# Self-attention of a decoder layer: another order of the steps on four engines and on the DMA queue

## The chip, the cores and the metric

The kernel runs on one core of a Trainium2 chip. The metric is the device time of one execution in microseconds (us), as the median of several runs. The core has the engines TensorE (PE; its weight loads are shown apart as PEld), VectorE (DVE), ScalarE (ACT), GpSimd (POOL) and SyncE (SP), which here issues all DMAs. Each engine works through its own list of instructions in order, and the lists meet only at semaphores.

## The reference

A post-norm decoder layer on x of shape (64, 256, 256): 64 batches of 256 tokens with 256 features.

```python
x = _layernorm(x + _L0_attn_ref(x, ...))             # 16 heads of 16, window |i-j|<=32 plus 4 global tokens
x = _layernorm(x + _L0_xattn_ref(x, ctx_1024, ...))  # cross attention over 120 keys
x = _layernorm(x + _L0_ffn_ref(x, ...))              # 256 -> 1024 -> 256, fake-quantised, exact gelu
```

The change touches the first line alone. In it:

```python
q = proj(Wq, bq); k = proj(Wk, bk); v = proj(Wv, bv)
scores = jnp.einsum('bhsd,bhtd->bhst', q, k) * SCALE
scores = jnp.where(mask[None, None], scores, -jnp.inf)
attn = jax.nn.softmax(scores, axis=-1)
out = jnp.einsum('bhst,bhtd->bhsd', attn, v)
return jnp.einsum('bsd,ed->bse', out.transpose(0, 2, 1, 3).reshape(B, S, HIDDEN), Wo) + bo
```

## The kernel before

The three sublayers run one after the other, each with its own loop. Self-attention is a software pipeline over the 64 batches, written by `run_thirds`: in one round each engine calls `step(ahead, new, front, attend, end)`, and these five are five consecutive batches at five stages. The middle rounds are a hardware loop of three rounds each (`Fori`, L88), the first and last ones are written out. What a stage does, and the words for it in the orders:

- `ahead`: SP loads the transposed input xT (L242).
- `new`: PE projects q and k, each in two halves of 128 rows (words `q0 q1 k0 k1`, L335) and later v (`v`, L343). So that a bf16 product keeps fp32 accuracy, q and k are split in three bf16 parts. The first part is made by ACT per half (same words, `part0`, L447), DVE makes what is left (`rest`, L487), ACT the second part (`p2q`, `p2k`, `part1`, L452), POOL the third (`p3q`, `p3k`, `part2`, L289). SP then stacks the parts in rows of `qst` and `kst` with DMAs of 130 KB: 3 of the first part, 2 of the second, 1 of the third, for q and then for k, 12 in all (`stack`, L236).
- `front`: PE makes the 14 units of masked scores (`s`, L350 and L354), and DVE takes their row maxima (`s`, L503). The first `s` waits for all 12 stacking DMAs of its batch. POOL splits the negated maxima (`neg`, L309 to L315), PE transposes them (`nm`, L416), ACT copies them (L470) and SP puts them as three more rows into `qst` (L262).
- `attend`: PE makes the same scores the other way round with the maximum already subtracted (`e`, L376), and its first one waits for those three rows; ACT takes the exponential (`e`, L458), POOL clears what lies outside the window for 10 of the 14 units (`m`, L298 and L302), and PE multiplies by v in four groups (`pv`, L395; group g waits until the first 5, 8, 10 and 14 units are ready). POOL adds the output bias to the residual input (`resid`, L284), which SP has loaded (L245).
- `end`: DVE turns the products (`ta`, `tb`, L510 and L513), divides by the row sums (`norm`, L516 and L520) and turns again (`t2`, L527), PE applies the output weights (`wo`, L428), DVE adds the residual and takes the statistics (`y`, L534 to L543), ACT starts the square root (`ln`), DVE finishes it and scales (`xo`, L548 to L555), SP stores (L258).

The order of these words within a round is one string for each engine (`SELF_PE` and so on, L103 to L106); each engine plays its own. SP's order is that of the code in its `step`. The scores use two PSUM banks in turn, so unit u+2 waits for DVE's maxima of unit u; q and k use two others, so `k0` on PE waits for DVE's `q0`, and `k1` for `q1`.

Of the kernel before, what the change touches and what calls it, by code (L numbers as in the profile page):

```python
# [12 lines left out]
P = 128  # L13
# [30 lines left out]
def lone_wait(engine, passed, count, *waits):  # L44


    waits = [(s, v if isinstance(v, int) else engine.to_reg(engine.snap(v))) for s, v in waits if s is not None]
    if not all(isinstance(v, int) for _, v in waits):
        engine.wait_ge(passed, count)
    for s, v in waits:  # L50
        wait(engine, s, v)
# [48 lines left out]

ON_POOL = (0, 1, 2, 3, 4, 5, 6, 8, 10, 11)

SELF_PE = """s q0 s s q1 e s e s e k0 e s e s k1 s s e wo e e pv e s s e e pv s e s pv s e e v nm pv"""  # L103
SELF_ACT = """q0 e e e q1 e e k0 p2q k1 e e e e p2k e e e ln e e nm"""
SELF_DVE = """s tb s q0 s norm s s q1 s s t2 s s k0 y k1 s s ta s s s xo v"""
SELF_POOL = """resid m m m m m p3q m m m p3k m m neg"""  # L106


def numbered(plan):
# [15 lines left out]
def self_attention(nc, nb, d, heads, xT_in, x_in, weights, x_out, ident_f, ident_b, mask0, mask1, mask2):  # L125
    wqk, wv, wo, bqk, bv, bo = weights
# [6 lines left out]
    units = len(E_ORDER)  # L133
    with ExitStack() as ctx:
# [16 lines left out]
        xb = [sb(f"xb{i}", [P, qt, d]) for i in range(3)]  # L151
# [5 lines left out]
        v = [sb(f"v{i}", [P, qt, heads, dh + 1]) for i in range(3)]  # L157
# [16 lines left out]
        xo = [sb(f"xo{i}", [P, qt, d]) for i in range(3)]  # L174
# [4 lines left out]
        ready = sem("constants_loaded")  # L179
# [3 lines left out]
        xb_loaded = [sem(f"xb_loaded{i}") for i in range(3)]  # L183
        stacked = [[sem(f"{'qk'[i]}_stacked{j}") for j in range(3)] for i in range(2)]
        nm_loaded = [sem(f"nm_loaded{i}") for i in range(3)]
        x_stored = [sem(f"x_stored{i}") for i in range(3)]
# [3 lines left out]
        st_done = sem("st_done")  # L190
# [3 lines left out]
        p1_ready = sem("p1_ready")  # L194
        r1_ready = sem("r1_ready")
        p2_ready = sem("p2_ready")
        p3_ready = sem("p3_ready")
# [11 lines left out]
        y_ready = sem("y_ready")  # L209
# [6 lines left out]
        xo_ready = sem("xo_ready")  # L216

        n_const = 16 * 6
# [4 lines left out]
        @block.sync  # L223
        def _(sp):
            sp.dma_start(w_qk[:], wqk.rearrange("b k p r -> p b k r")).then_inc(ready, 16)
            sp.dma_start(b_qk[:], bqk).then_inc(ready, 16)
            sp.dma_start(w_v[:], wv.rearrange("(k p) e -> p k e", p=P)).then_inc(ready, 16)
            sp.dma_start(b_v[:], bv.partition_broadcast(P)).then_inc(ready, 16)
            sp.dma_start(w_o[:], wo.rearrange("(k p) e -> p k e", p=P)).then_inc(ready, 16)
            sp.dma_start(b_o[:], bo.partition_broadcast(P)).then_inc(ready, 16)  # L230

            def stack(b, i, p):

                for slot in (Q_PARTS, K_PARTS)[i][p]:
                    to = (qst, kst)[i][b.slot][slot * dh:(slot + 1) * dh, :, :].rearrange("e (h b) c -> e h (b c)", b=2)
                    sp.dma_start(to, part[i][p][:].rearrange("r b c -> r (b c)")).then_inc(stacked[i][b.slot], 16)  # L236

            def step(ahead, new, front, attend, end):
                if ahead is not None:
                    a = ahead  # L240
                    lone_wait(sp, ready, n_const, (v_done, a.count(1, -2)))
                    sp.dma_start(xT[a.slot][:], xT_in[a.n].rearrange("k p c -> p k c")).then_inc(xT_loaded[a.slot], 16)  # L242
                if attend is not None:
                    lone_wait(sp, ready, n_const, (y_ready, attend.count(1, -2)))
                    sp.dma_start(xb[attend.slot][:], x_in[attend.n].rearrange("(t p) e -> p t e", p=P)).then_inc(xb_loaded[attend.slot], 16)  # L245
                if new is not None:
                    b = new
                    for i in range(2):
                        lone_wait(sp, ready, n_const, (p1_ready, b.count(4, 2 * i + 2)), (st_done, b.count(units, -2 * units)))
                        stack(b, i, 0)  # L250
                        lone_wait(sp, ready, n_const, (p2_ready, b.count(2, i + 1)))
                        stack(b, i, 1)
                        lone_wait(sp, ready, n_const, (p3_ready, b.count(2, i + 1)))
                        stack(b, i, 2)
                if end is not None:
                    o = end
                    lone_wait(sp, ready, n_const, (xo_ready, o.count(2, 2)))
                    sp.dma_start(x_out[o.n].rearrange("(t p) e -> p t e", p=P), xo[o.slot][:]).then_inc(x_stored[o.slot], 16)  # L258
                if front is not None:
                    f = front  # L260
                    lone_wait(sp, ready, n_const, (nmT_ready, f.count(1, 1)))
                    sp.dma_start(qst[f.slot][srows:srows + 3, :, :],  # L262
                                 nmT[:]).then_inc(nm_loaded[f.slot], 16)

            run_thirds(sp, nb, step, -3)
            for i in range(3):
                sp.wait_ge(x_stored[i], 16 * ((nb - i + 2) // 3))
# [1297 lines left out]
```

## Time and profile before

| | us |
|---|---|
| median of 3 runs | 3126.82 |
| lowest and highest | 3124.9, 3129.56 |
| profiled execution, its time | 3132.34 |
| its span, first to last instruction | 3130.6 |
| PE busy | 2787.5 (89%) |
| DVE busy | 2478.2 (79%) |
| ACT busy | 1720.1 (55%) |
| POOL busy | 1335.0 (43%) |

The profiled execution took 1.7 us more than its span, and 5.5 us more than the median. The granted TensorE clock has a mean of 0.966 over the span. Self-attention fills about the first 1460 us. Busy shares are means over three sublayers; for the change only the rounds of self-attention matter, and they repeat about every 21.6 us.

### The profile page before, as it was taken

How to read it: one execution, taken by the hardware profiler on the slowest of the kernel's cores; microseconds unless marked ns; L12 is line 12 of the kernel's file. 1: busy time of each engine (PE TensorE's matmuls, PEld its weight loads, DVE VectorE, ACT ScalarE, POOL GpSimd, SP SyncE). 2: the span in 40 equal slices, each digit the busy share in tenths (PEclk: the TensorE clock that was granted, in tenths of full speed). 3: DMA queues.
4: the chain of work that ended last, by engine and by line, in shares of the span. 5: the costliest groups of instructions: out<-in, count | busy, mean ns of one | idle time of the engine just before them, and what ended most of it. 6: DMA issues, size and time to landing. Idle time of an engine off the chain costs nothing. (4 is left out here: it accounts for less than half of the span.)

```text
span 3130.6 us, 77290 instructions
## 1 busy us (share of the span) xinstructions
PE 2787.5 (89%) x21650; PEld 1950.6 (62%) x21714; DVE 2478.2 (79%) x5422; ACT 1720.1 (55%) x3331; POOL 1335.0 (43%) x2306
## 2 busy tenths in 40 slices
PE   4999999999999999995788888888884899899998
PEld 3666666666666666663566666665662344788887
DVE  2787787877877778784799999999996788577776
ACT  2454454544545445452577767777762688444444
POOL 4666665666656666563222223222220444112111
PEclk8999999999999999997899999999996899999999
DMA  5666767767667676662777778778772687555554
GB/s 85 112 112 111 112 111 112 111 111 112 111 110 111 111 111 109 113 107 60 131 154 151 153 153 153 151 154 155 151 145 64 238 305 295 195 188 181 201 185 144
DMA packets 377425, 444.53 MB, mean 142 GB/s; under 512 B 87440, under 2 KB 303632, under 8 KB 377360
## 3 DMA queue, kind: packets, MB, share of 16 engines
q1 hardware_dynamic: 377360, 443.73, 66.6%
q8 instruction: 33, 0.54, 0.1%
q14 instruction: 32, 0.26, 0.0%
HBM read 146.81 MB, written 117.44 MB: 84 GB/s over the span
## 5 line engine op out<-in xcount | busy, mean ns | idle before, releaser
L458 ACT ACTIVATE probs<-bank 128x512 f32<-128x512 f32 (+2 forms) x896 | 488.6, 569 | 418.1 <-PE bank L376 412.8
L503 DVE TENSOR_REDUCE negmax<-bank 128x2 f32<-128x512 f32 (+2 forms) x896 | 553.5, 645 | 154.4 <-PE bank L354 152.2
L1430 PE MATMUL bank_f<-w2q,hq 128*128 128x256 f32 x2048 | 443.7, 380 | 6.9 <-ACT hq L1445 6.9
L1430 PEld LDWEIGHTS bank_f<-w2q,hq 128*128 128x128 f32 x2048 | 390.1, 191 | 60.4 <-ACT hq L1445 7.2
L354 PE MATMUL bank<-kst,qst 96*128 96x256 bf16 (+1 forms) x2048 | 333.1, 253 | 58.0 <-DMA kst<-part2k 52.6
L302 POOL TENSOR_SCALAR_AFFINE_SELECT probs<-probs 124x438 f32<-124x438 f32 (+1 forms) x640 | 347.6, 543 | 78.5
L350 PE MATMUL bank<-mask,ident_b 128*128 128x512 bf16 (+2 forms) x832 | 307.1, 369 | 34.5 <-DVE negmax L503 16.5
L376 PE MATMUL bank<-qst,kst 99*128 99x256 bf16 (+1 forms) x2048 | 317.2, 254 | 3.6 <-DMA qst<-nmT 2.6
L986 DVE TENSOR_REDUCE negmax<-bank 128x4 f32<-128x480 f32 x512 | 311.8, 650 | 9.8 <-PE bank L802 8.8
L932 ACT ACTIVATE probs<-bank 120x512 f32<-120x512 f32 x512 | 284.1, 593 | 50.6 <-PE bank L813 47.0
L335 PE MATMUL bank<-xT,w_qk 128*128 128x260 f32 x1024 | 272.3, 389 | 23.3 <-DVE bank L479 23.1
L298 POOL TENSOR_SCALAR_AFFINE_SELECT probs<-probs 124x182 f32<-124x182 f32 (+1 forms) x640 | 256.4, 401 | 26.4 <-ACT probs L458 25.9
L354 PEld LDWEIGHTS bank<-kst,qst 96*128 96x128 bf16 x2048 | 193.2, 98 | 119.2 <-issue 2.5
L802 PE MATMUL bank<-kst,qst 96*128 96x120 bf16 x2048 | 189.5, 223 | 85.3 <-DMA qst<-part2q 70.7
L284 POOL TENSOR_TENSOR xb<-xb,b_o 128x512 f32<-128x512 f32 x64 | 82.7, 1292 | 397.6 <-DMA xb<-in_x 397.6
L1338 PE MATMUL bank_f<-xh,w1i 128*128 128x512 bf16 x1024 | 223.6, 382 | 26.2 <-POOL xh L1306 26.2
L395 PE MATMUL bank<-probs,v 128*17 128x256 f32 (+1 forms) x4096 | 231.6, 344 | 6.2 <-POOL probs L302 4.8
L1414 POOL TENSOR_TENSOR xr<-xr,b 128x1024 f32<-128x1024 f32 x32 | 79.5, 2485 | 359.4 <-DMA xr<-x_scratch 359.4
L376 PEld LDWEIGHTS bank<-qst,kst 99*128 99x128 bf16 x2048 | 179.7, 98 | 78.9 <-ACT probs L458 20.1
L802 PEld LDWEIGHTS bank<-kst,qst 96*128 96x128 bf16 x2048 | 134.9, 101 | 143.1 <-issue 68.2
L813 PE MATMUL bank<-qst,kst 99*120 99x256 bf16 x1024 | 200.8, 290 | 2.9 <-ACT probs L932 2.7
L335 PEld LDWEIGHTS bank<-xT,w_qk 128*128 128x128 f32 x1024 | 176.0, 192 | 42.8 <-issue 23.0
(170 smaller groups left out, 5233.1 us busy)
## 6 DMA issues: line engine op xcount, KB each, us to landing
hidden_scratch<-hid SPq DMA_DIRECT2D x96, 512.0 KB, 2.7
back<-hidden_scratch SPq DMA_DIRECT2D x96, 512.0 KB, 5.2
x_scratch<-xo SPq DMA_DIRECT2D x128, 256.0 KB, 2.2
qst<-part0q SPq DMA_DIRECT2D x192, 130.0 KB, 3.9
kst<-part0k SPq DMA_DIRECT2D x192, 130.0 KB, 4.4
qst<-part0q SPq DMA_DIRECT2D x192, 128.0 KB, 3.8
xT<-in_xT SPq DMA_DIRECT2D x64, 260.0 KB, 2.8
qst<-part1q SPq DMA_DIRECT2D x128, 130.0 KB, 4.4
```

What stands on the lines that cost most here:

```text
L298: nc.gpsimd.affine_select(out=pr[:, :, after:cols], in_=pr[:, :, after:cols], compare_op=ALU.is_ge, fill=0.0, base=token + HALF - after, p ...
L302: nc.gpsimd.affine_select(out=pr[:, :, 4:upto], in_=pr[:, :, 4:upto], compare_op=ALU.is_ge, fill=0.0, base=4 + HALF - token, pattern=[[0, ...
L335: last = nc.tensor.matmul(f_bank[i % 2][:, 0:wide], w_qk[:, i, k, :], xT[b.slot][:, k, :], start=(k == 0), stop=(k == dk - 1))
L350: nc.tensor.matmul(bank[:, 0:nh * cols], ident_b[:], (mask0, mask1)[t][:, 0:nh, :], start=True, stop=False, skip_group_check=True)
L354: last = nc.tensor.matmul(bank[:, i * cols:(i + 1) * cols], still[0:srows, j, t * P:(t + 1) * P], moving[0:srows, j, wide - cols:wide], st ...
L376: last = nc.tensor.matmul(e_bank[e % 2][:, i * cols:(i + 1) * cols], kst[b.slot][0:srows + 3, j, key0[t]:key0[t] + P], qst[b.slot][0:srows ...
L458: nc.scalar.activation(probs[u][:], e_bank[i % 2][:, 0:nh * cols], ACT.Exp, scale=float(dh) ** -0.5).then_inc(probs_ready, 1)
L503: nc.vector.tensor_reduce(negmax[:, t, h0:h0 + nh], s_bank[i % 2][:, 0:nh * cols].rearrange("p (h k) -> p h k", k=cols), AX.X, ALU.max, ne ...
L802: last = nc.tensor.matmul(s_bank[u % 2][:, at:at + skv], qst[b.slot][0:srows, 2 * u + i, t * P:(t + 1) * P], kst[b.slot][0:srows, 2 * u + ...
L932: nc.scalar.activation(probs[i][0:skv, :], e_bank[i % 2][0:skv, :], ACT.Exp, scale=float(dh) ** -0.5).then_inc(probs_ready, 1)
L986: nc.vector.tensor_reduce(negmax[:, 2 * i:2 * i + 2, :].rearrange("p h t -> p (h t)"), s_bank[i % 2][:, 0:4 * skv].rearrange("p (a k) -> p ...
L1430: last = nc.tensor.matmul(banks[2 + c.parity][:, t * d:(t + 1) * d], hq[j % 2][:, i, t * P:(t + 1) * P], w2q[:, 2 * j + i, :], start=(j + ...
```

## The change

It moves steps and changes none of them: every instruction keeps its size and its count, and so does every DMA. Five things change places.

- On PE `q0` and `q1` follow each other after two `s`; `k0` and `k1` come one `s` and one `e` earlier; `v` moves in front of `e`, `pv`, `nm`, `pv`.
- On ACT `q1` comes after one `e`, `k1` in front of `p2q`, and `p2k` after 7 `e` where it was after 9.
- On DVE `tb` opens the round, `norm` comes in front of `q0`, `k0` and `k1` follow `t2`, and `y` follows the tenth `s`.
- On POOL `resid` moves from the first place to the last, and `p3q` comes after 4 `m` where it was after 5.
- On SP the load of xb comes ahead of that of xT, and the maxima's rows (`nmT`) go ahead of the store of the batch at its end.

```diff
-SELF_PE = """s q0 s s q1 e s e s e k0 e s e s k1 s s e wo e e pv e s s e e pv s e s pv s e e v nm pv"""
+SELF_PE = """s s q0 q1 s e s e k0 e s e s k1 s e s e wo e s s e e pv s e e s pv e s e s v e pv nm pv"""
...
             def step(ahead, new, front, attend, end):
+                if attend is not None:
+                    t = attend
+                    lone_wait(sp, ready, n_const, (y_ready, t.count(1, -2)))
+                    sp.dma_start(xb[t.slot][:], x_in[t.n].rearrange("(t p) e -> p t e", p=P)).then_inc(xb_loaded[t.slot], 16)
                 if ahead is not None:
                     a = ahead
                     lone_wait(sp, ready, n_const, (v_done, a.count(1, -2)))
                     sp.dma_start(xT[a.slot][:], xT_in[a.n].rearrange("k p c -> p k c")).then_inc(xT_loaded[a.slot], 16)
-                if attend is not None:
...
-                if end is not None:
-                    o = end
-                    lone_wait(sp, ready, n_const, (xo_ready, o.count(2, 2)))
-                    sp.dma_start(x_out[o.n].rearrange("(t p) e -> p t e", p=P), xo[o.slot][:]).then_inc(x_stored[o.slot], 16)
                 if front is not None:
                     f = front
                     lone_wait(sp, ready, n_const, (nmT_ready, f.count(1, 1)))
                     sp.dma_start(qst[f.slot][srows:srows + 3, :, :],
                                  nmT[:]).then_inc(nm_loaded[f.slot], 16)
+                if end is not None:
+                    o = end
+                    lone_wait(sp, ready, n_const, (xo_ready, o.count(2, 2)))
+                    sp.dma_start(x_out[o.n].rearrange("(t p) e -> p t e", p=P), xo[o.slot][:]).then_inc(x_stored[o.slot], 16)
```

The loop over `i in range(2)` around `stack` is written out in the new text with the same calls in the same order.

ACT, from the start of a round, before (`part0q` is `q0` and `q1`, `part0k` is `k0` and `k1`, `part1q` is `p2q`, `probs` is `e`):

```order
L447 ACTIVATE part0q<-bank_0,b_qk 128x260
L458 ACTIVATE probs_0<-bank_0 128x512 x2
L458 ACTIVATE probs_0<-bank_0 128x492
L447 ACTIVATE part0q<-bank_0,b_qk 128x260
L458 ACTIVATE probs_0<-bank_0 128x512
L458 ACTIVATE probs_0<-bank_0 128x492
L447 ACTIVATE part0k<-bank_0,b_qk 128x260
L452 ACTIVATE part1q<-restq 128x520
L447 ACTIVATE part0k<-bank_0,b_qk 128x260
```

and the same stretch of the changed kernel:

```order
L453 ACTIVATE part0q<-bank_0,b_qk 128x260
L464 ACTIVATE probs_0<-bank_0 128x512
L453 ACTIVATE part0q<-bank_0,b_qk 128x260
L464 ACTIVATE probs_0<-bank_0 128x512
L464 ACTIVATE probs_0<-bank_0 128x492
L453 ACTIVATE part0k<-bank_0,b_qk 128x260
L464 ACTIVATE probs_0<-bank_0 128x512
L453 ACTIVATE part0k<-bank_0,b_qk 128x260
L458 ACTIVATE part1q<-restq 128x520
```

The second half of q stands behind one exponential now and stood behind three; `part1q` stands behind both halves of k, and behind one exponential less.

DVE, from the start of a round, before (`negmax` is `s`, `restq` is `q0` and `q1`):

```order
L503 TENSOR_REDUCE negmax<-bank_0 128x2
L513 STREAM_TRANSPOSE o_turn<-bank_0 128x512
L503 TENSOR_REDUCE negmax<-bank_0 128x2
L487 SCALAR_TENSOR_TENSOR restq<-bank_0,b_qk,part0q 128x260
L503 TENSOR_REDUCE negmax<-bank_0 128x2
L516 RECIPROCAL rsum<-o_turn 128x32
L520 TENSOR_TENSOR o_norm<-o_turn,rsum 128x2x8x16 x2
L503 TENSOR_REDUCE negmax<-bank_0 128x2 x2
L487 SCALAR_TENSOR_TENSOR restq<-bank_0,b_qk,part0q 128x260
```

and in the changed kernel:

```order
L519 STREAM_TRANSPOSE o_turn<-bank_0 128x512
L509 TENSOR_REDUCE negmax<-bank_0 128x2 x2
L522 RECIPROCAL rsum<-o_turn 128x32
L526 TENSOR_TENSOR o_norm<-o_turn,rsum 128x2x8x16 x2
L493 SCALAR_TENSOR_TENSOR restq<-bank_0,b_qk,part0q 128x260
L509 TENSOR_REDUCE negmax<-bank_0 128x2 x2
L493 SCALAR_TENSOR_TENSOR restq<-bank_0,b_qk,part0q 128x260
```

The transpose and the two normalising products stand ahead of the first `restq` now.

POOL, across the end of a round, before (`nm_parts` closes `neg`, `xb` is `resid`, the AFFINE_SELECTs are `m`, two to a unit, `part2q` is `p3q`):

```order
L313 TENSOR_TENSOR nm_parts<-nm_rest,v_0 128x2x16 [waits nm_step_0]
L315 TENSOR_TENSOR nm_parts<-nm_rest,nm_parts 128x2x16 [waits nm_step_0]
L284 TENSOR_TENSOR xb_0<-xb_0,b_o 128x512 [waits xb_loaded2_0]
L298 AFFINE_SELECT probs_0<-probs_0 124x2x91 [waits probs_ready_0]
L302 AFFINE_SELECT probs_0<-probs_0 124x2x219 [waits masked_0]
```

and in the changed kernel at the same place:

```order
L319 TENSOR_TENSOR nm_parts<-nm_rest,v_0 128x2x16 [waits nm_step_0]
L321 TENSOR_TENSOR nm_parts<-nm_rest,nm_parts 128x2x16 [waits nm_step_0]
L290 TENSOR_TENSOR xb_0<-xb_0,b_o 128x512 [waits xb_loaded1_0]
L304 AFFINE_SELECT probs_0<-probs_0 124x2x91 [waits probs_ready_0]
L308 AFFINE_SELECT probs_0<-probs_0 124x2x219 [waits masked_0]
```

The instructions follow each other as before, but the residual is that of the batch before: its wait is for the load of slot 1 where it was for that of slot 2, a whole round older.

## Rows read from the trace of the kernel before

**Rows 1.** The page's head; then one line's instructions: first and last start.

```profile
span 3130.6 us, 77290 instructions
...
L516 DVE RECIPROCAL rsum<-o_turn x64: 333/346/354, 90.6 to 1451.0; 128x32 f32<-128x32 f32 x64
```

**Rows 2.** Busy time by stretch (us; PE, PEld, DVE, ACT, POOL; clock; DMA share; GB/s).

```profile
100.00:1230.00 1130.00, 1065.68 (x9362) 736.76 (x9412) 900.74 (x1873) 571.27 (x1197) 708.65 (x1404) 1.00 0.69 111
```

**Rows 3.** Waits, 300 to 1100 us: in total, times, longest.

```profile
POOL xb L284 <- DMA xb<-in_x: 230.6, 37, 7.0
...
PE bank L354 <- DMA kst<-part2k: 36.3, 36, 1.5
```

**Rows 4.** Timeline of one round: start, duration, instruction, [idle before <- releaser].

```profile
563.99 0.10 PEld L350 LDWEIGHTS bank<-mask,ident_b 128*128 128x128 bf16 x1 [1.47 <-issue]
...
565.25 0.71 DVE L513 STREAM_TRANSPOSE o_turn<-bank 128x512 f32<-128x512 f32 x1
...
567.06 1.27 POOL L284 TENSOR_TENSOR xb<-xb,b_o 128x512 f32<-128x512 f32 x1 [5.60 <-DMA xb<-in_x]
...
567.19 0.10 PEld L350 LDWEIGHTS bank<-mask,ident_b 128*128 128x128 bf16 x1
...
567.58 1.81 ACT L458 ACTIVATE probs<-bank 128x512 f32<-128x512 f32 x3 [1.49 <-PE bank L376]
...
567.63 0.21 PEld L376 LDWEIGHTS bank<-qst,kst 99*128 99x128 bf16 x2
...
567.94 1.16 DVE L520 TENSOR_TENSOR o_norm<-o_turn,rsum 128x256 f32<-128x256 f32 x2
...
569.82 1.90 SPq L236 DMA_DIRECT2D qst<-part0q  x3
...
570.85 1.04 PE L335 MATMUL bank<-xT,w_qk 128*128 128x260 f32 x4
...
571.45 0.64 ACT L452 ACTIVATE part1q<-restq 128x520 bf16<-128x520 f32 x1
...
571.98 0.48 ACT L447 ACTIVATE part0k<-bank,b_qk 128x260 bf16<-128x260 f32 x1
...
572.16 1.19 SPq L236 DMA_DIRECT2D qst<-part1q  x2
...
573.60 1.17 POOL L289 TENSOR_TENSOR part2q<-restq,part1q 128x520 bf16<-128x520 f32 x1
...
574.84 0.55 SPq L236 DMA_DIRECT2D qst<-part2q  x1
...
583.69 0.56 PEld L395 LDWEIGHTS bank<-probs,v 128*17 128x17 f32 x16
...
584.26 0.77 SPq L262 DMA_DIRECT2D qst<-nmT  x1
```

**Rows 5.** The same timeline, where the next round starts.

```profile
585.49 0.10 PEld L350 LDWEIGHTS bank<-mask,ident_b 128*128 128x128 bf16 x1 [1.24 <-issue]
```

**Rows 6.** SP's timeline in the round before, which starts at 542.05.

```profile
542.05 0.10 PEld L350 LDWEIGHTS bank<-mask,ident_b 128*128 128x128 bf16 x1 [0.71 <-issue]
...
554.22 0.55 SPq L236 DMA_DIRECT2D qst<-part2q  x1
```

**Rows 7.** Stacking DMAs at 569.8, 572.2 and 579.5: issue to landing.

```profile
DMA to landing us min/median/max: 3.4/3.4/3.4
...
DMA to landing us min/median/max: 4.3/4.3/4.3
...
L236 SPq DMA_DIRECT2D kst<-part2k x1: 547/547/547, 579.5 to 579.5; - x1
...
DMA to landing us min/median/max: 5.7/5.7/5.7
```

**Rows 8.** Two lines of DVE, 300 to 1100 us: ns min/median/max.

```profile
L520 DVE TENSOR_TENSOR o_norm<-o_turn,rsum x74: 418/560/1525, 307.6 to 1090.4; 128x256 f32<-128x256 f32 x74
...
L555 DVE TENSOR_SCALAR xo<-xo,mv,rstd x74: 401/412/423, 300.1 to 1082.6; 128x256 f32<-128x256 f32 x74
```

More of the change, by code:

```diff
@@ L101 @@
 ON_POOL = (0, 1, 2, 3, 4, 5, 6, 8, 10, 11)
-SELF_PE = """s q0 s s q1 e s e s e k0 e s e s k1 s s e wo e e pv e s s e e pv s e s pv s e e v nm pv"""
-SELF_ACT = """q0 e e e q1 e e k0 p2q k1 e e e e p2k e e e ln e e nm"""
-SELF_DVE = """s tb s q0 s norm s s q1 s s t2 s s k0 y k1 s s ta s s s xo v"""
-SELF_POOL = """resid m m m m m p3q m m m p3k m m neg"""
+SELF_PE = """s s q0 q1 s e s e k0 e s e s k1 s e s e wo e s s e e pv s e e s pv e s e s v e pv nm pv"""
+SELF_ACT = """q0 e q1 e e k0 e k1 p2q e e e p2k e e e e e e ln e nm"""
+SELF_DVE = """tb s s norm q0 s s q1 s s t2 k0 k1 s s s s y s s s s ta xo v"""
+SELF_POOL = """m m m m p3q m m m m p3k m m neg resid"""
 def numbered(plan):
@@ L242, in step @@
                     sp.dma_start(xT[a.slot][:], xT_in[a.n].rearrange("k p c -> p k c")).then_inc(xT_loaded[a.slot], 16)
-                if attend is not None:
-                    lone_wait(sp, ready, n_const, (y_ready, attend.count(1, -2)))
-                    sp.dma_start(xb[attend.slot][:], x_in[attend.n].rearrange("(t p) e -> p t e", p=P)).then_inc(xb_loaded[attend.slot], 16)
                 if new is not None:
                     b = new
[L248 to L254, printed above, removed]
-                if end is not None:
-                    o = end
-                    lone_wait(sp, ready, n_const, (xo_ready, o.count(2, 2)))
-                    sp.dma_start(x_out[o.n].rearrange("(t p) e -> p t e", p=P), xo[o.slot][:]).then_inc(x_stored[o.slot], 16)
+                    lone_wait(sp, ready, n_const, (p1_ready, b.count(4, 2)), (st_done, b.count(units, -2 * units)))
+                    stack(b, 0, 0)
+                    lone_wait(sp, ready, n_const, (p2_ready, b.count(2, 1)))
+                    stack(b, 0, 1)
+                    lone_wait(sp, ready, n_const, (p3_ready, b.count(2, 1)))
+                    stack(b, 0, 2)
+                    lone_wait(sp, ready, n_const, (p1_ready, b.count(4, 4)))
+                    stack(b, 1, 0)
+                    lone_wait(sp, ready, n_const, (p2_ready, b.count(2, 2)))
+                    stack(b, 1, 1)
+                    lone_wait(sp, ready, n_const, (p3_ready, b.count(2, 2)))
+                    stack(b, 1, 2)
                 if front is not None:
```

## The prediction

> **What bounds the kernel now.** I read the busy shares by stretch first, then the waits, then one round's timeline on all engines, then the landings of the stacking DMAs. In the rounds of self-attention PE is busy 1065.68 of 1130 us, 94.3% [rows 2]; no other engine is over 80%, and the clock is at its full level. So a change of order can give back at most PE's idle time. The round's length comes from the line that runs once a batch: 64 starts from 90.6 to 1451.0 us, 21.6 us apart [rows 1], with 62 rounds or so at the full pattern. PE's work in a round is 0.943 x 21.6 = 20.4 us; the mask product of the first score unit has no matmul record after its wait (the first matmul row of a round is that of L354), some 0.2 us, so about **20.65 us** is the floor, and 0.95 us a round, 59 us in all, the most that can be had.
>
> The idle time has one owner. In 800 us PE waits 36.3 us for the last stacking DMA of k, 1.0 us in each of 36 rounds [rows 3]. What makes that DMA late? In the round from 563.99 to 585.49 [rows 4, 5] the first of the 12 is issued at 569.82, 5.83 us after the round's start, and lands 3.4 us later at 573.2; the last is issued at 579.5 and takes 5.7 us, to 585.2 [rows 7]. Between are 11 more landings in 12.0 us, 1.1 us each. The last one took 2.3 us more than the first although nothing was wrong with it: it stood in line. So in such a round the DMAs are a stream that never runs dry, its length is 12 x 1.1 us, and **what moves the end is when the stream starts and whether it runs dry**; when the last part is computed matters little. PE's next round starts 0.25 us after the last landing.
>
> The round before it (542.05 to 563.99, 21.94 us) shows the other case: `part2q` is issued at 554.22, 12.2 us into the round, against 10.85 in the next [rows 4, 6]. `p3q` on POOL stands behind five masked units and `resid`, and `resid` waits for the load of xb, up to 7.0 us of POOL's idle time [rows 3]. All of k's DMAs stand behind `part2q` on SP, so there the stream runs dry and the round is 0.4 us longer. This comes about every third round.
>
> **The change, part by part**, in us from the start of a round.
>
> *ACT's `q1` behind one exponential.* The row of three exponentials takes 1.81 us and starts 3.6 after the round's start [rows 4]. The same two halves of q and three score units stand in front of PE's first `e` before and after, so that exponential stays at 3.6 to 4.2. Two of the three, 1.2 us, now go behind `q1`. SP issues the first stack when `q1` is done: 5.83 - 1.2 = 4.65, landing at 8.05.
>
> *`p2q` behind `k1`.* This works against it. `part1q` ran at 571.45, 7.46 into the round, to 8.10. Now it waits for the second half of k. PE's `k1` starts at 6.86 (570.85) and its activation ran at 7.99; one `s` (567.19 to 567.63, 0.44) and one `e` (the same matmuls without the mask product, about 0.3) go behind it, so PE has it at 6.1, and from product start to ACT it was 1.13: 7.3 to 7.8. Then `p2q` to **8.4**, 0.3 later than before. SP issues at 8.5; the DMA lands 3.4 after that when the line is empty, at 11.9. Three landings from 8.05 on would let it land at 11.4 were it ready: the stream is dry for 0.5. Before, it landed at 572.16 + 4.3 = 12.5 [rows 4, 7]. So of 1.2 gained at the front 0.6 is left.
>
> *`resid` last, `p3q` after four units.* POOL starts its masks when the first exponential is done (4.2) and no longer behind xb (`resid` started at 3.1 and took 1.27). Five units and `resid` took from 567.06 to 573.60, 6.5 us, so a unit is 1.05: four end at 8.5, and `p3q` runs from 8.5 to 9.7 and is in SP's hand before the second `part1q` is out (9.7). It was 9.6 to 10.8, and over 12 in the third rounds. The stream does not run dry again; `p3k` has the same eight units in front of it and ends about 1 us earlier, with 3 us to spare. So eight more landings follow the one at 11.9: 11.9 + 8 x 1.1 = 20.7, and the next round starts at **20.9**.
>
> *DVE.* `tb` in front costs nothing while the last `pv` (weights from 19.7) is done before the next round's first maxima. Then `tb` 0.71, two maxima of 0.69, `norm`, `q0` 0.48: PE's `k0`, which now stands at 3.9, needs `q0`. `norm` is 0.35 + 2 x 0.42 if its two products run alone; but they take a median of 0.56 and up to 1.5 us [rows 8], and in the round shown 1.16 for the pair, with `resid` on POOL from 567.06 to 568.33 beside them [rows 4]. In its new place, some 2 us after the start, POOL has nothing to do. So 0.2 (PE still finishes `pv`) + 0.71 + 1.38 + 1.19 + 0.48 = 3.95: no wait, or 0.1. `k0`, `k1` and `y` further down have slack: the tenth maxima end near 12, `y` takes 2.1, and the group of products that needs its bank comes at 18.
>
> *`v`, `pv`, `nm` and SP's order.* PE's `nm` stays the second to last, just ahead of the last `pv` (19.7), with POOL's `neg` done by 19. `nmT` is issued at 20.3 as now, without the store in front of it; `e` needs it at 2.9 of the next round. A shorter round takes 0.7 off a slack of more than 1. The store, xb and xT now follow each other after it; at 0.4 us of issue each they are gone by 2 us into the round, before the first stack. Hidden.
>
> **Sum.** DMA stream 20.9, PE's floor 20.65 plus a wait or two of 0.1: I take 20.85. 21.6 - 20.85 = 0.75 a round, x 62 = 46.5 us. Against the profiled execution: 3132.3 - 46.5 = 3085.8, and its distance to the median is 5.5: **3080 us**. For the unknown ends: at PE's floor 59 us (3068); with the dry time doubled (another 0.3 a round, 21.15) 28 us (3099).
>
> **Rivals.**
>
> *POOL and DVE now meet elsewhere.* `resid` (1.27 us) runs from about 19, when DVE scales its output (`xo`, two of 0.41) and then turns to `v` and `tb`. The products of `norm` show that a DVE instruction can be held for most of POOL's 1.27. If both of `xo` are held, `v` and `tb` start 0.3 to 0.6 later, `k0` on PE waits as long, and the round is 21.15 to 21.45: 9 to 28 us off, 3099 to 3118. Against it: beside the small instructions of `neg`, `xo` keeps 401 to 423 ns [rows 8]. Chance 0.17.
>
> The Trainium skill (GPSIMD Engine Reference, Key points) says that GpSimd shares its SBUF interfaces with VectorE and contends with DVE instructions that run in a two-port mode or have two SBUF inputs. The trace agrees for the products of `norm`, which have two (418 ns alone, up to 1525). `xo` has one tensor input and at 412 ns is no faster than they are, so by that rule it would not be held, and the sum stays as it is; were it held, the rival above is the price.
>
> *The stream is bound by its own length.* If the loads and the store, now bunched ahead of the stacks, push the first stack back by what `q1` gains, or if 1.1 us is stretched, the last landing stays near 21.2 and only the third rounds gain: 0.1 a round, 6 us or less, no change that can be told. For it: the DMA share is 0.69 already [rows 2]. Against: bunched, they end by 5, the first stack's data move after 6. Chance 0.11.
>
> *Slower: `p2q` late.* The whole stream hangs on `p2q` now: last landing = its end + 0.1 + 3.4 + 8.8. Today's 21.25 is reached with its end at 9.0, 0.6 after my 8.4; beyond it every us costs 62 us. If PE's `k1` waits for DVE's `q1` (behind `tb`, `norm` and four maxima) until 7.3, `p2q` ends at 9.6, the round takes 22.1, and the time is 3132.3 - 5.5 + 31 = 3158. My DVE sum puts `q1` at 5.8, against 6.1 wanted, so this needs 1.2 us of delay there. Chance 0.07.
>
> *Better than PE's floor*, since my floor counts waits as work or the first and last rounds gain too: under 3063. Chance 0.05.
>
> **How the numbers follow.** Forecast 0.60 (3063 to 3099), rivals 0.17, 0.11, 0.07, 0.05. The range 3063 to 3115 leaves out the 0.05 below, the 0.07 slower and the 0.11 unchanged less a little, and holds the rest. A measurement of this kernel can tell about 0.2%, 6 us, from no change. Faster: 0.60 + 0.17 + 0.05 and 0.01 of the others, 0.83; same 0.10; slower 0.07.
>
> **What would show it.** The round is 20.8 to 21.0 us, and all rounds are alike. First stack issued 4.6 to 4.7 into a round; `part1q` at 8.5; `part2q` before 10.5; PE's wait for the last stack falls from 1.0 to 0.3 us or less. `norm`'s products take 0.42 each with a median like the minimum. PE's busy share is 97 to 98%. POOL's `resid` waits for no DMA. It is wrong if PE waits at `k0` or `k1` for `restq`, if `xo` grows over 0.45, or if `e` waits for `nmT`.

## The result, and the profile after

The changed kernel takes 3050.71 us (3 runs, 3048.83 to 3055.21), before it was 3126.82. The ratio is 0.9759 with a 95% interval of 0.9736 to 0.9781: 2.4% faster, 76 us where 46.5 were forecast, and below the forecast's range.

The page of the profiled execution (3055.21 us), to be laid beside the table of before: the span, then busy time by engine.

```profile
span 3053.5 us, 77286 instructions
...
PE 2772.8 (91%) x21650; PEld 1964.3 (64%) x21714; DVE 2420.7 (79%) x5422; ACT 1702.7 (56%) x3331; POOL 1323.9 (43%) x2306
```

PE's busy time has hardly moved (2787.5 before), and its share has risen by two points because the span is shorter. No work went: even the 14.7 us by which busy time fell are none, since PE runs the same products (more on this in the section on why the prediction was wrong). The reciprocal that runs once a batch dates all 64 rounds, as in [rows 1]; then the same line between 300 and 1100 us, and its neighbours on DVE and POOL:

```profile
L522 DVE RECIPROCAL rsum<-o_turn x64: 332/343/353, 89.4 to 1373.9; 128x32 f32<-128x32 f32 x64
...
L522 DVE RECIPROCAL rsum<-o_turn x39: 332/344/346, 314.6 to 1093.6; 128x32 f32<-128x32 f32 x39
...
L526 DVE TENSOR_TENSOR o_norm<-o_turn,rsum x78: 417/422/427, 315.0 to 1094.4; 128x256 f32<-128x256 f32 x78
...
L561 DVE TENSOR_SCALAR xo<-xo,mv,rstd x78: 406/411/415, 310.2 to 1089.6; 128x256 f32<-128x256 f32 x78
...
L290 POOL TENSOR_TENSOR xb<-xb,b_o x39: 1387/1389/1393, 310.7 to 1089.7; 128x512 f32<-128x512 f32 x39
```

The 64 starts span 1284.5 us and spanned 1360.4: 75.9 us, so the whole gain lies in the rounds of self-attention. Between 300 and 1100 us the mean round is (1093.6 - 314.6) / 38 = **20.50 us**; the same sum for the kernel before gives 21.72, and 62 x 1.22 = 75.6. The products of `norm` are down from a median of 560 to 422 ns, and `xo` stands at 411 where it was 412 [rows 8].

The busy time of 100 to 1230 us (columns as in [rows 2]):

```profile
100.00:1230.00 1130.00, 1114.58 (x9940) 791.25 (x9988) 903.19 (x1988) 592.19 (x1268) 744.54 (x1489) 1.00 0.73 118
```

PE is busy 98.6%, against 94.3%. The waits of 300 to 1100 us answer to [rows 3]. Both rows are the same gap, at the start of a round; for 37 of them the profile names no releaser. It holds the first unit's mask product, which has no record here, about 0.22 us of work a round (shown at the run with SP's order put back). So of 0.28 us hardly 0.1 is waiting:

```profile
PE bank L360 <- issue: 10.4, 37, 0.4
...
PE bank L360 <- DMA kst<-part2k: 0.8, 2, 0.4
```

And one round, to lie beside [rows 4]. It starts at 558.85.

```profile
558.85 0.10 PEld L356 LDWEIGHTS bank<-mask,ident_b 128*128 128x128 bf16 x1 [0.49 <-issue]
...
563.46 1.89 SPq L236 DMA_DIRECT2D qst<-part0q  x3
...
566.09 0.48 ACT L453 ACTIVATE part0k<-bank,b_qk 128x260 bf16<-128x260 f32 x1 [0.54 <-PE bank L341]
...
566.46 0.63 ACT L458 ACTIVATE part1q<-restq 128x520 bf16<-128x520 f32 x1
...
567.16 1.19 SPq L236 DMA_DIRECT2D qst<-part1q  x2
567.29 1.17 POOL L295 TENSOR_TENSOR part2q<-restq,part1q 128x520 bf16<-128x520 f32 x1
568.55 0.55 SPq L236 DMA_DIRECT2D qst<-part2q  x1
...
574.08 0.55 SPq L236 DMA_DIRECT2D kst<-part2k  x1
...
577.33 1.39 POOL L290 TENSOR_TENSOR xb<-xb,b_o 128x512 f32<-128x512 f32 x1
...
579.33 0.10 PEld L356 LDWEIGHTS bank<-mask,ident_b 128*128 128x128 bf16 x1 [0.37 <-issue]
```

The first stack goes 4.61 us into the round (5.83 before), `part1q` at 8.31, `part2q` at 9.70 and the last at 15.23. Landings, from the rows of those DMAs alone:

```profile
L236 SPq DMA_DIRECT2D kst<-part2k x1: 547/547/547, 574.1 to 574.1; - x1
...
DMA to landing us min/median/max: 5.0/5.0/5.0
```

It lands at 579.1, 20.27 us into the round, and the next round starts 0.23 us later. In the same way the first lands 3.3 us after its issue, `part1q` 3.3 and `part2q` 4.2.

### The profile page after: what moved, and what is told of

Its sections match the earlier page's. It is cut to its first block and busy times, and to the rows that moved or that the text cites. A ratio compares the mean times of both kernels' runs of the same rounds, so it can differ in the third digit from the quotient of the medians.

```text
span 3053.5 us, 77286 instructions
## 1 busy us (share of the span) xinstructions
PE 2772.8 (91%) x21650; PEld 1964.3 (64%) x21714; DVE 2420.7 (79%) x5422; ACT 1702.7 (56%) x3331; POOL 1323.9 (43%) x2306
## 5 line engine op out<-in xcount | busy, mean ns | idle before, releaser
L304 POOL TENSOR_SCALAR_AFFINE_SELECT probs<-probs 124x182 f32<-124x182 f32 (+1 forms) x640 | 246.6, 385 | 358.4 <-ACT probs L464 357.0
L992 DVE TENSOR_REDUCE negmax<-bank 128x4 f32<-128x480 f32 x512 | 311.6, 649 | 10.0 <-PE bank L808 9.1
L341 PE MATMUL bank<-xT,w_qk 128*128 128x260 f32 x1024 | 260.9, 388 | 23.0 <-DVE bank L485 23.0
L341 PEld LDWEIGHTS bank<-xT,w_qk 128*128 128x128 f32 x1024 | 182.3, 193 | 46.5 <-issue 23.0
L777 POOL TENSOR_TENSOR part2q<-restq,part1q 128x512 bf16<-128x512 f32 x64 | 74.2, 1159 | 297.4 <-ACT part1q L933 297.4
```

Of the source, the lines that this page charges most:

```text
L304: nc.gpsimd.affine_select(out=pr[:, :, after:cols], in_=pr[:, :, after:cols], compare_op=ALU.is_ge, fill=0.0, base=token + HALF - after, p ...
L341: last = nc.tensor.matmul(f_bank[i % 2][:, 0:wide], w_qk[:, i, k, :], xT[b.slot][:, k, :], start=(k == 0), stop=(k == dk - 1))
L992: nc.vector.tensor_reduce(negmax[:, 2 * i:2 * i + 2, :].rearrange("p h t -> p (h t)"), s_bank[i % 2][:, 0:4 * skv].rearrange("p (a k) -> p ...
```

## The experiments

The time of each is in us, with its ratio to the kernel before and the 95% interval. The mean round is worked out as above, from the reciprocal's starts between 300 and 1100 us. The last landing is that of `kst<-part2k`, counted from the round's first mask load: a mean over the rounds, for the last two rows that of one round. The granted clock is 1.00 in this stretch in every row but that of DVE's order put back (0.97).

| kernel | time | ratio | mean round | last landing |
|---|---|---|---|---|
| before | 3126.82 | | 21.72 | 21.49 |
| after | 3050.71 | 0.9759 | 20.50 | 20.27 |
| POOL's order alone | 3111.74 | 0.9945 | 21.45 | 21.21 |
| ACT's order alone | 3174.49 | 1.0141 | 22.37 | 22.14 |
| after, ACT's put back | 3165.27 | 1.0117 | 22.35 | 22.11 |
| after, `resid` first | 3070.09 | 0.9809 | 20.84 | 20.60 |
| after, SP's put back | 3052.33 | 0.9758 | 20.50 | 20.27 |
| after, `p2q` sooner | 3043.02 | 0.9723 | 20.37 | 19.97 |
| after, DVE's put back | 3352.82 | 1.0715 | 25.36 | 22.95 |
| after, PE's put back | 3275.98 | 1.047 | 24.08 | 22.3 |

### POOL's order alone

```diff
-SELF_POOL = """resid m m m m m p3q m m m p3k m m neg"""
+SELF_POOL = """m m m m p3q m m m m p3k m m neg resid"""
```

> The kernel before with POOL's new order alone: the residual last, the third part of q after four masked units. Theory 1 (the stream of 12 stacking DMAs sets the round: first issue, dry stretches, then 0.23 us from the last landing to PE's next round): the stream still starts at 5.83 us, since ACT's order is the old one, so only the late third rounds are mended: every round 21.45 to 21.5, against a mean of 21.7, 13 us less, 3112 to 3116. Theory 2 (PE's own small waits for DVE and POOL are what is gained, and the wait for the DMA is only where they gather): the normalising products fall to 0.42 us each, PE's wait in front of the sixth score unit goes, and the round falls to about 21.1, 37 us less, 3090.

Measured: 3111.74 us, 0.9945 (0.9926 to 0.9963). One of its starts of a round, and its wait for the last stack:

```profile
557.48 0.10 PEld L350 LDWEIGHTS bank<-mask,ident_b 128*128 128x128 bf16 x1 [1.30 <-issue]
```

```profile
PE bank L350 <- DMA kst<-part2k: 32.8, 38, 1.0
```

All rounds are alike at 21.45, so the slow third rounds are gone (0.27 us a round of the mean), while PE waits 0.9 us a round for the last stack, much as before. The products of `norm` are down to a median of 422 ns here too, the fall on which theory 2 built, and the round is not at 21.1. Theory 1 stands: POOL's order mends the third rounds and nothing else.

### ACT's order alone

```diff
-SELF_ACT = """q0 e e e q1 e e k0 p2q k1 e e e e p2k e e e ln e e nm"""
+SELF_ACT = """q0 e q1 e e k0 e k1 p2q e e e p2k e e e e e e ln e nm"""
```

> The kernel before with ACT's new order alone. Theory 1: the first stack goes out at 4.65 instead of 5.83, but the second part of q now waits for the second half of k, which PE still has at 6.99, so it ends at about 8.8, its DMA lands at 12.3 (12.6 before); POOL's late third part of q stays. The round stays at 21.4 to 21.7: 3115 to 3127. A theory that the early start of q alone brings the gain expects 1.1 us less a round, 3060.

Measured: 3174.49 us, 1.0141 (1.0124 to 1.0158): slower than before, and outside both expectations, no change to speak of (3115 to 3127) and 3060. Its waits of 300 to 1100 us:

```profile
ACT part1k L452 <- DVE restk L487: 61.9, 36, 1.9
...
PE bank L372 <- ACT probs L458: 39.0, 36, 1.3
```

`p2k` comes after 7 `e` now, and the rest of k that it reads comes on DVE behind `y`, as before. ACT stands there for 1.7 to 1.9 us a round, the exponentials behind it are late, and PE waits 1.1 us a round for their bank. The last landing still sets the round. It follows `part2q`, issued 12.43 us into the round on average (11.63 before): with PE's wait the store and `nmT` go later in the round, SP's loads stand behind them, and xb lands at 4.58 into the next round and no longer at 3.83, with `resid`, the masks and `p3q` behind it. The front of ACT's order has a price at its back. In the changed kernel DVE's new places of `k1` and `y` take it away; that they alone would do so in the old kernel was not run.

### The changed kernel with ACT's order put back

```diff
-SELF_ACT = """q0 e q1 e e k0 e k1 p2q e e e p2k e e e e e e ln e nm"""
+SELF_ACT = """q0 e e e q1 e e k0 p2q k1 e e e e p2k e e e ln e e nm"""
```

> The changed kernel with ACT's old order. Theory 1: the stream starts 1.2 us later again, at 5.8, and its 12 landings of 1.12 us end at 21.2, so the round is 21.4 to 21.5: 56 to 61 us more than the changed kernel, 3107 to 3112. Theory 2: ACT is busy 60% and its order hardly matters, at most 0.2 us a round: 3051 to 3063.

Measured: 3165.27 us, 1.0117 (1.01 to 1.0135). The direction was right, the size far off. The first stack, `part1q`, the last stack and the start of the next round, from its timeline:

```profile
542.04 1.88 SPq L236 DMA_DIRECT2D qst<-part0q  x3
...
545.94 1.19 SPq L236 DMA_DIRECT2D qst<-part1q  x2
...
552.52 0.55 SPq L236 DMA_DIRECT2D kst<-part2k  x1
...
558.11 0.10 PEld L356 LDWEIGHTS bank<-mask,ident_b 128*128 128x128 bf16 x1 [0.71 <-issue]
```

The round before began at 535.78, so the first stack goes at 6.26 where 5.8 was expected, and the last lands at 552.52 + 5.3 = 557.82, 0.29 ahead of the next round. The stream does not run through, as theory 1 had it: it is dry until `part1q`, issued at 10.16 where it was 8.31, and from there to the last landing it is 12.0 us, as in the changed kernel. In PE's new order `k0` and `k1` come sooner, and PE waits 0.7 us at `k1` and as much at the ninth `s`: both hang on DVE, which stands 1.6 us a round for `q1`, the step that ACT has behind its three `e`, and 1.4 for `k0` and `k1`.

### `resid` back in front on POOL

```diff
-SELF_POOL = """m m m m p3q m m m m p3k m m neg resid"""
+SELF_POOL = """resid m m m m p3q m m m m p3k m m neg"""
```

> The changed kernel with POOL's residual first in the round again, everything else on POOL as changed. Theory 1: xb lands at 4.5, the residual ends at 5.8, and the masks and the third part of q start 1.5 later; that part is issued at 11.1 instead of 9.6 and lands 0.65 later, with six landings behind it: round 21.1 to 21.3, 37 to 49 us more than the changed kernel, 3088 to 3100. If the residual's place doesn't matter (the order of ACT and PE alone brings the gain): 3051 to 3056. The normalising products stay at 0.42 each, since they are over before xb lands.

Measured: 3070.09 us, 0.9809 (0.9793 to 0.9825), about half of the loss expected. Its waits:

```profile
POOL xb L290 <- DMA xb<-in_x: 226.5, 38, 6.8
...
PEld bank L401 <- POOL probs L308: 12.3, 29, 0.8
```

The waiting for xb is what it was [rows 3], and with it rounds of unequal length come back, 20.5 to 21.2 us. `part2q` is issued 10.86 into the round, as in the better rounds of before, and the last landing moves by 0.33. So `resid` in the last place is worth some 20 us here; POOL's whole order was worth 15 with the others old.

### The changed kernel with SP's order put back

The load of xb behind that of xT, and the store ahead of `nmT`, as before.

> The changed kernel with SP's old order: the load of xT ahead of that of xb, and the store ahead of the rows of the maxima. Theory 1: neither is in the stream and nothing waits for them; the output is ready at 18.8, before the maxima at 20.1, so the store delays nothing: 3049 to 3053, round 20.50.

Measured: 3052.33 us, 0.9758 (0.9743 to 0.9773), the mean round (1093.8 - 314.8) / 38 = 20.50. SP's order is worth nothing that can be told.

The two traces, of the same round, settle something else. The busy time of 300 to 1100 us, the changed kernel and then this one:

```profile
300.00:1100.00 800.00, 788.83 (x7026) 560.25 (x7063) 639.42 (x1406) 419.40 (x899) 526.48 (x1054) 1.00 0.73 118
...
300.00:1100.00 800.00, 797.30 (x7065) 560.70 (x7064) 639.43 (x1407) 419.44 (x899) 526.41 (x1055) 1.00 0.73 118
```

The first has 37 products fewer than weight loads, one a round, and they are the first unit's mask products; the second has them all. So that product is 8.47 us in 39 rounds, 0.22 us a round, and it is work.

### `p2q` ahead of `k1` again

```diff
-SELF_ACT = """q0 e q1 e e k0 e k1 p2q e e e p2k e e e e e e ln e nm"""
+SELF_ACT = """q0 e q1 e e k0 e p2q k1 e e e p2k e e e e e e ln e nm"""
```

> The changed kernel, with the second part of q on ACT in front of the second half of k, in the 0.55 us in which ACT waits there. Theory 1 (the stream of stacking DMAs sets the round): that part is issued at 7.3 instead of 8.3, the stream no longer runs dry, its last landing comes at about 20.0 instead of 20.27, and PE's next round, 0.23 later, is at the end of PE's own work, 20.35 to 20.4: 6 to 9 us less than the changed kernel, 3042 to 3045. If the changed kernel's round is already PE's own length, nothing: 3050 to 3051.

Measured, over 5 runs: 3043.02 us, 0.9723 (0.9709 to 0.9736), within the time expected. It is the fastest of all. Its interval touches that of the changed kernel, but not that of the run with SP's order put back (0.9743 to 0.9773), which has the changed kernel's round and was timed beside it. What tells them apart best is the round. Its reciprocal, and then its busy time:

```profile
L522 DVE RECIPROCAL rsum<-o_turn x39: 332/333/335, 311.6 to 1085.7; 128x32 f32<-128x32 f32 x39
```

```profile
300.00:1100.00 800.00, 800.00 (x7128) 563.60 (x7126) 638.79 (x1415) 431.30 (x904) 530.58 (x1062) 1.00 0.78 119
```

(1085.7 - 311.6) / 38 = 20.37 us, every round alike, and PE is busy 800.00 of 800 us. `part1q` goes at 7.29 in place of 8.31, the last landing is at 19.97, 0.40 before the next round, and no longer decides. What is left, 20.37, is PE's own length in this order, as far as a profile can tell: busy time can hold short stalls, so it is a bound from above.

### Stacking DMAs of half the rows, new and old order

Each stacking DMA carries only the first 64 of its 128 rows; the other rows of `qst` and `kst` are set to zero once at the start, in six memsets, some 19 us that the times below contain.

```diff
-                    to = (qst, kst)[i][b.slot][slot * dh:(slot + 1) * dh, :, :].rearrange("e (h b) c -> e h (b c)", b=2)
-                    sp.dma_start(to, part[i][p][:].rearrange("r b c -> r (b c)")).then_inc(stacked[i][b.slot], 16)
+                    to = (qst, kst)[i][b.slot][slot * dh:slot * dh + dh // 2, :, :].rearrange("e (h b) c -> e h (b c)", b=2)
+                    sp.dma_start(to, part[i][p][0:P // 2].rearrange("r b c -> r (b c)")).then_inc(stacked[i][b.slot], 16)
```

> The changed kernel with each of the 12 stacking DMAs carrying half its rows (the other rows of each part are zeros set once at the start, so scores are computed from half of the features; all instructions and counts stay the same). It takes the stream out of the way and shows what is left of the round. Theory 1: PE's own length, last products at 19.54 plus 0.83, 20.35 to 20.4 us. The floor of the prediction, 20.65, would have it no shorter than it is (20.50).

> The kernel before with the same halved stacking DMAs (scores from half of the features, all counts the same). The prediction called 20.65 us the least that a round of PE's work can take. If that was right, the round falls from 21.7 to 20.65 or more; if the busy share counts stalls as work, the round may go lower in the best rounds, 20.4 to 20.6, and 20.6 to 20.9 on average, since the masks behind xb still hold PE back.

Measured, one execution each: 3059.39 us with a mean round of 20.37 in the new order, 3123.03 us with 21.31 in the old. The first says again that 20.37 is what is left when the stream does not decide, by another way than `p2q`: there the last landing is at 19.22, 1.05 sooner than in the changed kernel. The second told little: in the old order the last landing is at 21.03 on average, and the next round starts 0.2 to 0.3 later in 33 of 38 rounds. (The profile names no landing for these DMAs; these are the last updates of their semaphores.) The wait that is left, and the busy rows of the second:

```profile
PE bank L354 <- DMA kst<-part2k: 10.7, 25, 0.7
```

```profile
300.00:1100.00 800.00, 776.16 (x6785) 533.28 (x6784) 653.18 (x1355) 412.83 (x865) 507.63 (x1016) 1.00 0.36 76
```

The DMA share was about 0.70 in this window with full DMAs and is 0.36: each one kept half the engines busy for about as long, so that landings in a row came 1.0 us apart in place of 1.1. And in the old order the stream is dry until `part2q`, which went at 12.15 on average here (11.63 before), behind `resid` and an xb that landed at 4.36 (3.83 before). As an experiment on the old order's floor it fell short.

### One stacking DMA for each part, old order

```diff
-                for slot in (Q_PARTS, K_PARTS)[i][p]:
+                for slot in (Q_PARTS, K_PARTS)[i][p][0:1]:
```

Six a batch in place of twelve, and what waits for them counts to half; the rows left out are set to zero once, as above.

> The kernel before with 6 stacking DMAs a batch where it has 12: only the first copy of each part is stacked, the other rows stay zero (so scores are computed from a part of the splitting products; all compute instructions stay). The stream is half as long and can't be what PE waits for. Then PE waits in the old order only for DVE's maxima in front of the sixth unit (0.3) and for POOL's masks (0.3): 20.9 to 21.0 us a round, and PE never waits for the last stack. If the floor of the prediction was right: 20.65 plus these waits, 21.2.

Measured, one execution: 3094.72 us, a mean round of 21.02, as expected where the floor of 20.65 was too high; its best rounds take 20.74. Its busy time and its waits:

```profile
300.00:1100.00 800.00, 778.85 (x6863) 541.28 (x6898) 658.24 (x1371) 417.07 (x877) 508.97 (x1029) 1.00 0.29 77
```

```profile
PEld bank L399 <- POOL probs L306: 28.8, 53, 0.8
...
PE bank L399 <- POOL probs L306: 12.3, 31, 0.6
```

With the stream out of the way PE waits for no stack, and the old order is still 0.65 us a round behind 20.37. Most of what the waits name in that is PE in front of a `pv` whose masks POOL has not done. So of the 1.35 us between the old round and PE's own length in the new order, 0.7 was the stream and 0.65 lay behind it, ready to take its place; the new orders remove both. A part of the 0.65 seems to come with the shorter round itself: SP's loads stand behind `nmT` of the round before, and xb lands 4.74 us into a round where it was 3.83, with POOL's masks behind it.

### The two last `pv` next to each other

From the kernel with `p2q` sooner:

```diff
-SELF_PE = """s s q0 q1 s e s e k0 e s e s k1 s e s e wo e s s e e pv s e e s pv e s e s v e pv nm pv"""
+SELF_PE = """s s q0 q1 s e s e k0 e s e s k1 s e s e wo e s s e e pv s e e s pv e s e s v e nm pv pv"""
```

> The changed kernel with the second part of q sooner on ACT (as before in this study) and, on PE, the transposes of the maxima ahead of the last two groups of products, which then follow each other. In the rounds of 20.37 us no engine or DMA holds PE up; what is left between its instructions are 0.13 us before and 0.27 us after each group of products. If those are costs of changing over, one pair of them goes: 0.4 less, of which 0.2 is given back because POOL's split of the maxima ends at 18.5 and the transposes would stand at 18.4. Theory 1 (stream: last landing 19.97 plus 0.23) allows 20.2. Both: rounds of 20.2 us, 10 us less than the kernel with the part of q sooner alone, 3033. If the gaps are not changeover costs: 3043 or, with the wait for the split, up to 3055.

Measured, over 5 runs: 3050.64 us, 0.9747 (0.9731 to 0.9763), a mean round of 20.48. My theory was that the 0.27 us without a weight load behind a `pv` is a price of changing over, which a pair would pay once. It fell. The rows of a `pv` and of what follows it (from the kernel with `p2q` sooner):

```profile
552.08 0.56 PEld L401 LDWEIGHTS bank<-probs,v 128*17 128x17 f32 x16
552.08 0.91 PE L401 MATMUL bank<-probs,v 128*17 128x256 f32 x16
...
552.91 0.12 PEld L422 LDWEIGHTS bank<-ident_b,nm_parts 128*48 128x48 bf16 x2 [0.27 <-issue]
```

The 16 products take 0.91 us and their loads 0.56; the gap in the loads is the products catching up, and PE has work all through it. From its first load to the load of what follows, a pair took 1.54 us where two groups apart take 0.83 each, so hardly anything was saved, and the transposes of `nm`, now earlier, waited 0.2 to 0.36 us for POOL's `neg`.

### The changed kernel with DVE's order put back

```diff
-SELF_DVE = """tb s s norm q0 s s q1 s s t2 k0 k1 s s s s y s s s s ta xo v"""
+SELF_DVE = """s tb s q0 s norm s s q1 s s t2 s s k0 y k1 s s ta s s s xo v"""
```

> The changed kernel with DVE's old order. What is left of the second half of k then comes behind the statistics, at 12.4 to 12.9 instead of 8.0 to 8.4. ACT stands at the second part of k until 13.0 (11.1), its exponentials behind it start 1.9 later, PE waits about 1.1 for them in front of the tenth, and POOL's third part of k is issued at 17.0, landing at 20.5 to 21.2. Theory 1 and this chain together: 21.5 to 21.9 a round, 61 to 85 us more than the changed kernel, 3112 to 3136. If DVE's order matters only through its own small waits: 0.3 a round, 3070.

Measured: 3352.82 us, 1.0715 (1.0691 to 1.0739), 302 us over the changed kernel where 61 to 85 were expected. Its waits of 300 to 1100 us, 32 rounds:

```profile
ACT part1k L458 <- DVE restk L493: 102.7, 32, 3.2
...
PEld bank L378 <- ACT probs L464: 77.7, 32, 2.4
```

This is the wait of the run with ACT's order alone, longer: `p2k` stands early on ACT and its input late on DVE, behind `y`. ACT waits 3.2 us a round, and PE 2.4 for ACT; 1.5 more go at `k1` and `wo`. The last landing is 2.4 us ahead of the next round, so here the stream decides nothing.

A part of the loss is TensorE's clock, which the expectation did not count. Two rounds that follow each other, and 3.4 us of the second:

```profile
572.31:597.22 24.91, 21.28 (x184) 14.20 (x181) 16.94 (x36) 10.75 (x23) 13.80 (x27) 1.00 0.51 97
597.22:623.20 25.98, 22.67 (x184) 14.71 (x182) 17.76 (x36) 10.75 (x23) 13.80 (x27) 0.93 0.50 93
...
615.10:618.50 3.40, 3.40 (x27) 1.47 (x25) 0.87 (x2) 1.30 (x3) 2.73 (x5) 0.50 0.35 84
```

PE stood idle for 2.23 us ahead of 614.34, waiting for ACT, and from 615.10 the granted clock was 0.50 for 3.4 us, 1.2 in place of 2.4 GHz: a `pv` took 1.60 us there and 0.90 in the round before, which had the same wait and kept its clock. The stretch of 300 to 1100 us has 15 rounds of 26.0 us, each with one such fall, and 16 of 24.8 to 24.9 with none. So the clock costs 1.1 us in every second round, 0.5 on average, some 33 of the 302 us; with the 2.4 and 1.5 us of waits that makes 4.4 of the 4.86 us a round, and the rest is open.

### The changed kernel with PE's order put back

```diff
-SELF_PE = """s s q0 q1 s e s e k0 e s e s k1 s e s e wo e s s e e pv s e e s pv e s e s v e pv nm pv"""
+SELF_PE = """s q0 s s q1 e s e s e k0 e s e s k1 s s e wo e e pv e s s e e pv s e s pv s e e v nm pv"""
```

> The changed kernel with PE's old order and everything else as changed. Theory 1 (the last landing sets the round, and it follows the end of p2q): in PE's old order k0 and k1 stand one s and one e later, about 0.75 us. ACT's p2q stands behind k1, so it ends at 8.23 + 0.75 = 9.0 us into the round, its first DMA goes at 9.1 in place of 8.31, the last landing is at 21.0 and the round 21.25 us: 0.75 x 62 = 46 us more than the changed kernel, 3090 to 3105, with the first stack still issued at 4.6. Theory 2 (PE's order matters only through its own idle time, the stream has slack for p2q): the round stays at 20.5 to 20.6 us and the time at 3051 to 3058. Theory 3, as in the runs where one engine's order was put back alone: the orders fit each other or they do not. ACT now wants k1 after four exponentials and PE gives it after five, so that PE waits for a bank at its fifth e, and the round is over 21.5 us, 3115 or more.

Measured: 3275.98 us, 1.047 (1.0442 to 1.0499), a mean round of 24.08. Theory 1 and 2 fell, and of theory 3 the size held and the place did not. Its waits of 300 to 1100 us:

```profile
DVE negmax L509 <- PE bank L360: 175.3, 133, 3.5
PEld bank L356 <- DVE negmax L509: 119.8, 134, 1.5
```

PE waits 3.6 us a round for DVE's row maxima and hardly for ACT. In its old order PE makes seven score units ahead of `k1` and two right behind it, while DVE has done six maxima when it comes to `k0` and `k1`: in one round, which starts at 546.30, the ninth unit (557.25) waits 1.5 us for the seventh maxima. Then PE's tenth unit stands behind `wo`, three `e` and `pv`, and DVE's tenth maxima, ahead of `y`, wait 3.5 us for it. The last stack lands at 22.3, 1.8 before the next round.

## Why the prediction was wrong

The mechanism was the one described, and each dated step of it came within half a microsecond. The steps in the order of the prediction:

- *What bounds the kernel.* Right. In before, after, POOL's alone, ACT's alone, ACT's put back, `resid` first and SP's put back the mean round is the last landing plus 0.23 or 0.24 us, over 1.9 us of landings.
- *`q1`.* First stack 4.65 forecast, 4.61 measured.
- *`p2q`.* Its end was forecast at 8.4 and came at 8.24 (567.09 - 558.85), and its DMA was issued at 8.31. The loss named for it is real: with `p2q` ahead of `k1` it is issued 1.02 us sooner and the last landing is 0.30 sooner.
- *`p3q`.* End 9.7 forecast, 9.61 measured; `part2q` issued at 9.70, before 10.5 as asked for, and all rounds alike. POOL's order alone gave 0.27 us a round.
- *DVE and the rival on the port.* `norm` 0.42 each as forecast. `xo` did not grow (411 ns), so the rival is refuted: it was `resid` that grew, from a median of 1270 ns before to 1389, with nothing waiting for it. That this comes of `xo` is shown by POOL's order alone, where `resid` runs beside `v` and no `xo` and stays at 1264. The Trainium skill (GPSIMD Engine Reference, Key points) has GpSimd contend with a DVE instruction in a two-port mode or with two SBUF inputs; for DVE's side this trace agrees, with `norm` at 422 ns when POOL is idle and `xo` unheld beside `resid`. It does not agree with the prediction's reading that `xo` stands outside the rule, since `resid` grew beside it.
- *SP.* Nothing, as forecast.

What failed were sizes, three terms of the sum of 0.75 us a round, where 1.22 was measured:

1. **PE's floor of 20.65.** The step that failed is "PE's work in a round is 0.943 x 21.6": it took the busy share for work. The products are the same in every order, and yet the share times the round gives 20.37 us of busy PE at a round of 20.37, 20.43 at 20.50 (SP's put back), 20.48 at 20.84 (`resid` first), 20.59 at 21.45 (POOL's alone) and 21.06 at 22.35 (ACT's put back), each with all mask products on record. The longer PE is held up, the more of it reads as busy. The 0.2 us added for the mask product without a record was right (0.22). For the kernel before, 0.943 x 21.72 + 0.22 is 20.70, and 0.33 of that is no work; that the prediction's 20.4 lies at 20.37 is luck, a share that is too high times a round that is too short. The floor set the lower end of the range: "59 us the most that can be had" was really (21.72 - 20.37) x 62 = 84 us. It also held up the sum: with the stream's true 20.50 it would still have stopped at 20.65. The rival that came true is the one given 0.05, "my floor counts waits as work", under 3063.
2. **The stream's end of 20.7.** It was 20.27. `p2q`'s DMA went 0.2 sooner (8.31 for 8.5) and landed 3.3 after its issue, not 3.4, and the 8 landings behind it took 20.27 - 11.6 = 8.65 us against 8.8. This is what moved the middle of the forecast.
3. **The round that the gain is counted from.** 21.6 is the mean of all 64 rounds, the short ones at the edges with them; a middle round was 21.72. 20.85 was a middle round, so 0.1 x 62 = 6 us were lost in the subtraction.

Together: 20.85 - 20.50 = 0.35, and 21.72 - 21.6 = 0.12, 0.47 us a round or 29 us, which is the whole miss (76 - 46.5).

One thing in the reasoning was right only by luck. I priced the orders one by one as if each could stand alone. No order of ACT, DVE or PE can: put back alone, they cost 115, 302 and 225 us against the changed kernel, more than the whole gain. ACT's early `p2k` needs DVE's `k1` ahead of `y`, and DVE's late `y` needs PE's four units there. I did check `k0` and `k1` for waits, but `p2k` on ACT, the step that punished ACT's order alone, is not in the prediction.

What stays open: why the landings are 1.1 us apart at all, and what PE's and DVE's new orders together do under ACT's old one, beyond the 1.2% loss of the run that also had POOL's.

## What to carry to other kernels

Find the engine's own length first, from a stretch in which it is busy all the time, and take the baseline from the middle rounds alone; a busy share near the top counts stalls as work, so a floor made of it is too high. Where a round ends on the last of a queue of DMAs, date the issue and landing of each, and count from the one at which the queue last ran dry. Orders of engines that meet at semaphores are one thing, so price a reordering also at the places where one engine's new order meets its partner's input (here `p2k` behind `y`), and expect that half of it is worse than none.

## What I had not expected of the hardware

- A stacking DMA with half the rows (65 KB, to 8 partitions of `qst` where it was 16) is hardly shorter: the share of the DMA engines falls to half (0.36 for 0.70), and landings in a row come 1.0 us apart where they were 1.1.
- Beside DVE's scaling, POOL's `tensor_tensor` of 128x512 grew from 1270 to 1389 ns, while the DVE instruction kept its 411. Beside the two-input products of `norm` it was the other way round: POOL kept a median of 1.27 us, and DVE went from 418 up to 1525 [rows 8]. It is not so in every run: with six stacking DMAs a batch, POOL took up to 1.50 us beside `norm`.
- Busy time of PE between 300 and 1100 us reads 754.04 us for the kernel before, 20.47 a round, or 20.69 with the mask product that has no record, against 20.37 when nothing holds it up: "busy" holds 0.3 us a round of standing still.
- In the run with DVE's order put back, PE's wait of 2.23 us was followed by 3.4 us at half the granted clock in one round and by none in the next: the same wait did not always cost the clock.
